# Node degrees by a search in the sorted targets instead of one-hot products, in a four-layer graph network

**Trace summary.** One profiled execution on the slowest core, in us unless ns is written; L12 is line 12 of the kernel. 1 busy time (PEld: TensorE's weight loads), 2 busy tenths in 40 slices (PEclk: granted clock), 3 DMA queues, 4 the chain that ended last, 5 costly groups with the idle time before them and its releaser, 6 DMA issues. The chain is left out here.

```text
span 7807.8 us, 117490 instructions
## 1 busy us (share of the span) xinstructions
PE 4721.5 (60%) x26407; PEld 3515.9 (45%) x26407; DVE 4481.7 (57%) x13238; ACT 665.0 (9%) x1645; POOL 4507.1 (58%) x4785
## 2 busy tenths in 40 slices
PE   1367777622222245555546666673799999509965
PEld 0256666512222244455525555531455555307744
DVE  7733333352233245555557777757566666649967
ACT  0011111100000000000010000012011111101122
POOL 0067777657777767777727777710566666205631
PEclk9955555555555567777768888876555555559977
DMA  1032222235555545555525555512888898504420
GB/s 60 18 113 53 52 52 52 64 110 150 149 149 149 140 139 159 153 161 156 158 89 150 148 150 149 148 43 89 225 247 250 247 249 248 134 6 120 123 52 12
DMA packets 954095, 998.71 MB, mean 128 GB/s; under 512 B 402155, under 2 KB 715699, under 8 KB 953579
## 3 DMA queue, kind: packets, MB, share of 16 engines
q1 hardware_dynamic: 663683, 490.72, 23.8%
q0 software_dynamic: 173296, 438.96, 19.5%
q10 hardware_dynamic: 117024, 68.06, 2.8%
HBM read 816.09 MB, written 181.12 MB: 128 GB/s over the span
## 5 line engine op out<-in xcount | busy, mean ns | idle before, releaser
L1156 DVE TENSOR_SCALAR l_hot<-iota,rel 128x128 f32<-128x128 f32 x3328 | 773.2, 300 | 875.8 <-PE l_sums L1340 675.4
L1126 POOL DMA_INDIRECT l_ks<-kvm,l_idx x832 | 787.6, 947 | 441.0 <-issue 327.4
L1126 POOL DMA_INDIRECT l_msg<-hs,l_idx x832 | 845.6, 1016 | 291.9 <-issue 215.2
L1126 POOL DMA_INDIRECT l_xs<-x,l_idx x832 | 808.9, 972 | 348.7 <-issue 223.8
L1126 POOL DMA_INDIRECT l_kvs<-kv,l_idx x832 | 804.9, 967 | 283.3 <-issue 224.9
L801 POOL DMA_INDIRECT sorted_rows<-l_rows,l_to_i x832 | 806.9, 970 | 267.0 <-issue 223.1
L851 PE MATMUL l_q<-l_slab,l_pt 128*128 128x128 bf16 x2496 | 303.7, 311 | 771.4 <-DVE l_pt L747 765.0
L997 PE MATMUL l_backs<-l_low,l_back 128*128 128x128 f32 x2080 | 400.8, 352 | 561.1 <-DVE l_low L962 558.8
L2082 PE MATMUL l_q<-l_slab,l_pt 128*128 128x256 bf16 x2496 | 682.4, 412 | 0.0
L851 PEld LDWEIGHTS l_q<-l_slab,l_pt 128*128 128x128 bf16 x2496 | 249.0, 144 | 826.2 <-DVE l_pt L747 537.0
L997 PEld LDWEIGHTS l_backs<-l_low,l_back 128*128 128x128 f32 x2080 | 340.8, 249 | 618.0 <-DVE l_low L962 615.9
(11 more groups left out here) (395 smaller groups left out, 8602.7 us busy)
## 6 DMA issues: line engine op xcount, KB each, us to landing
l_ea<-in_ea SPq DMA_DIRECT2D x416, 256.0 KB
l_places<-rel_rows SPq DMA_DIRECT2D x624, 128.0 KB, 3.5
l_back<-sorted_rows SPq DMA_DIRECT2D x260, 264.0 KB, 3.4
v_rows<-l_ks ACTq DMA_DIRECT2D x208, 256.0 KB, 5.1
l_v<-v_rows SPq DMA_DIRECT2D x208, 256.0 KB
l_slab<-q_parts SPq DMA_DIRECT2D x416, 96.0 KB
l_slab<-x_parts SPq DMA_DIRECT2D x208, 96.0 KB, 3.4
l_slab<-m_parts SPq DMA_DIRECT2D x208, 96.0 KB
```

What stands on the lines that cost most here:

```text
L1126: return eng.indirect_dma_start(out=out, out_offset=None, in_=table, in_offset=bass.IndirectOffsetOnAxis(ap=idx, axis=0))
L1156: made = eng.tensor_scalar(hot[:, slot(b), k, :], net.iota[:, :], place, None, ALU.is_equal)
```

**Starting point.**

| What | Value |
|---|---|
| Median of 3 runs (lowest, highest) | 7813.6 us (7812.06, 7823.24) |
| The profiled execution: its time, its span | 7809.48 us, 7807.8 us |
| Busy over the span: PE, DVE, ACT, POOL | 60%, 57%, 9%, 58% |
| 143.1 to 328.0 us (the counting loop): DVE busy, PE busy, POOL busy | 184.48, 73.80, 0.00 of 184.90 us |
| Granted TensorE clock, 143.1 to 328.0 us | 1.00 |
| 336 to 364 us (first projection): PE busy, granted clock | 15.66 us, 1.00 |
| Granted TensorE clock, 364 to 400 us; 510 to 800 us | 0.67; 0.50 |
| Software DMA queue (indirect transfers), whole span | 438.96 MB in 19.5% of 16 engines' span |
| `x_row` load, from issue to landing | 16.4 us |

**Reference program.**

```python
# setup_inputs
_o = jnp.argsort(dst, stable=True)
src = src[_o]
dst = dst[_o]
...
# first layer
loop = jnp.arange(N, dtype=edge_index.dtype)
dst = jnp.concatenate([edge_index[1], loop])
deg = jax.ops.segment_sum(jnp.ones_like(dst, dtype=x.dtype), dst, num_segments=N)
dinv = deg ** (-0.5)
norm = dinv[src] * dinv[dst]
```

**Change tried.** The host passes a further view of the same sorted targets, `dst_units` (208 rows of 512). For each tile of 128 nodes, VectorE compares the greatest target of all 208 units with the node's number and adds up the hits. That gives the unit in which the node's last edge lies. 52 indirect loads then bring that unit's row of 512 targets to each node's partition (128 rows of 2 KB each), and 52 further comparisons with accumulation count the targets that are not above the node. The degree is the difference between this count and that of the node below, which two small matmuls shift by one node. The one-hot arrays and their products are gone. The loads signal on four semaphores, 13 loads each.

```diff
-                eng.dma_start(dst_i[:, :], dram["dst_tiles"]).then_inc(loaded, 16)
+                eng.dma_start(most[:, :], everywhere(net.ends[1], NU)).then_inc(loaded, 16)
                 eng.dma_start(x_row[:, :, :], dram["x"].rearrange("(t p) d -> p t d", p=P)).then_inc(brought, 16)
...
             @block.gpsimd
             def _(eng):
-                eng.memset(zero[:, :], 0.0).then_inc(zeroed, 1)
+                eng.iota(node[:, :], pattern=[[P, NT]], base=0, channel_multiplier=1,
+                         allow_small_or_imprecise_dtypes=True).then_inc(built, 1)
...
+                eng.wait_ge(dve, 4 + NT)
+                for t in range(NT):
+                    gather(eng, rows_i[:, t, :], dram["dst_units"], unit_i[:, t:t + 1]).then_inc(got[t // (NT // 4)], 16)
...
             @block.vector
...
-                for i in turns(eng, NU // R):
-                    for b in range(R):
-                        u = i * R + b
-                        eng.wait_ge(used[b], i)
-                        eng.tensor_tensor(hot_lo[:, b], bc(net.iota[:, :].unsqueeze(1), [P, K4, P]),
-                                          bc(lo[:, bass.ds(u * K4, K4)].unsqueeze(2), [P, K4, P]), ALU.is_equal).then_inc(hot[b], 1)
-                        eng.tensor_tensor(hot_hi[:, b], bc(net.iota[:, 0:NT].unsqueeze(1), [P, K4, NT]),
-                                          bc(hi[:, bass.ds(u * K4, K4)].unsqueeze(2), [P, K4, NT]), ALU.is_equal).then_inc(hot[b], 1)
-                eng.wait_ge(counted, 1)
...
+                for t in range(NT):
+                    steps.done(eng.tensor_scalar(below[:, :], most[:, :], node[:, t:t + 1], 0.0, ALU.is_le, ALU.add, accum_out=unit[:, t:t + 1]))
+                    steps.settle()
+                steps.done(eng.tensor_scalar(unit[:, :], unit[:, :], float(NU - 1), None, ALU.min))
+                steps.settle()
+                steps.done(eng.tensor_copy(unit_i[:, :], unit[:, :]))
+                for t in range(NT):
+                    if t % (NT // 4) == 0:
+                        eng.wait_ge(got[t // (NT // 4)], 16 * (NT // 4))
+                    steps.done(eng.tensor_scalar(same[:, :], rows_i[:, t, :], node[:, t:t + 1], 0.0, ALU.is_le, ALU.add, accum_out=upto[:, t + 1:t + 2]))
+                    steps.settle()
+                steps.done(eng.scalar_tensor_tensor(out=upto[:, 1:NT + 1], in0=unit[:, :], scalar=float(UNIT), in1=upto[:, 1:NT + 1],
+                                                    op0=ALU.mult, op1=ALU.add))
...
             @block.tensor
...
-                for i in turns(eng, NU // R):
-                    for b in range(R):
-                        eng.wait_ge(hot[b], i * 2 + 2)
-                        for k in range(K4):
-                            mm = eng.matmul(counts[:, :], hot_lo[:, b, k, :], hot_hi[:, b, k, :], start=False,
-                                            stop=False, skip_group_check=True)
-                        mm.then_inc(used[b], 1)
...
+                eng.wait_ge(dve, 5 + 2 * NT)
+                eng.matmul(shifted[:, :], down[:, :], upto[:, 1:NT + 1], start=True, stop=False)
+                eng.matmul(shifted[:, :], corner[:, :], upto[:, 0:NT], start=False, stop=True).then_inc(moved, 1)
```

More of the change, by code:

```diff
@@ L636, in setup_degrees @@
     with n:
[L638 to L644, removed]
-        deg = n.sb("deg", [P, NT])
[L646 to L650, removed]
+        most = n.sb("most", [P, NU])
+        node = n.sb("node", [P, NT])
+        below = n.sb("below", [P, NU])
+        unit, upto = n.sb("unit", [P, NT]), n.sb("upto", [P, NT + 1])
+        unit_i = n.sb("unit_i", [P, NT], I32)
+        rows_i = n.sb("rows_i", [P, NT, UNIT], I32)
+        same = n.sb("same", [P, UNIT])
+        deg = n.sb("deg", [P, NT])
+        down, corner = n.sb("down", [P, P]), n.sb("corner", [P, P])
+        shifted = n.ps("shifted", [P, NT])
+        loaded, built, dve, moved, rooted, brought = (n.sem(x) for x in ("loaded", "built", "dve", "moved", "rooted", "brought"))
+        got = n.gather_sems("got", 4)
         with nc.Block() as block:
@@ L659, in _ @@
             def _(eng):
-                eng.memset(zero[:, :], 0.0).then_inc(zeroed, 1)
+                eng.iota(node[:, :], pattern=[[P, NT]], base=0, channel_multiplier=1,
+                         allow_small_or_imprecise_dtypes=True).then_inc(built, 1)
+                eng.memset(down[:, :], 0.0).then_inc(built, 1)
+                eng.memset(corner[:, :], 0.0).then_inc(built, 1)
+                eng.wait_ge(built, 3)
+                eng.affine_select(out=down[:, :], in_=down[:, :], compare_op=ALU.not_equal, fill=1.0,
+                                  base=-1, pattern=[[1, P]], channel_multiplier=-1).then_inc(built, 1)
@@ L662, in _ @@
+                eng.affine_select(out=corner[:, :], in_=corner[:, :], compare_op=ALU.not_equal, fill=1.0,
+                                  base=P - 1, pattern=[[P, P]], channel_multiplier=-1).then_inc(built, 1)
+                eng.wait_ge(dve, 4 + NT)
+                for t in range(NT):
+                    gather(eng, rows_i[:, t, :], dram["dst_units"], unit_i[:, t:t + 1]).then_inc(got[t // (NT // 4)], 16)
             @block.vector
             def _(eng):
+                steps = Steps(eng, dve)
@@ L664, in _ @@
+                steps.done(eng.memset(upto[:, :], 0.0))
+                steps.done(eng.memset(unit[:, :], 0.0))
+                steps.settle()
                 eng.wait_ge(loaded, 16)
-                steps = Steps(eng, dve)
-                steps.done(eng.tensor_scalar(hi_i[:, :], dst_i[:, :], 7, None, ALU.logical_shift_right))
-                steps.done(eng.tensor_scalar(lo_i[:, :], dst_i[:, :], P - 1, None, ALU.bitwise_and))
-                steps.settle()
-                steps.done(eng.tensor_copy(hi[:, :], hi_i[:, :]))
@@ L670, in _ @@
-                steps.done(eng.tensor_copy(lo[:, :], lo_i[:, :]))
-                steps.settle()
-                for i in turns(eng, NU // R):
-                    for b in range(R):
-                        u = i * R + b
-                        eng.wait_ge(used[b], i)
-                        eng.tensor_tensor(hot_lo[:, b], bc(net.iota[:, :].unsqueeze(1), [P, K4, P]),
-                                          bc(lo[:, bass.ds(u * K4, K4)].unsqueeze(2), [P, K4, P]), ALU.is_equal).then_inc(hot[b], 1)
-                        eng.tensor_tensor(hot_hi[:, b], bc(net.iota[:, 0:NT].unsqueeze(1), [P, K4, NT]),
-                                          bc(hi[:, bass.ds(u * K4, K4)].unsqueeze(2), [P, K4, NT]), ALU.is_equal).then_inc(hot[b], 1)
@@ L680, in _ @@
-                eng.wait_ge(counted, 1)
-                steps.done(eng.tensor_scalar(deg[:, :], counts[:, :], 1.0, None, ALU.add))
+                eng.wait_ge(built, 1)
+                for t in range(NT):
+                    steps.done(eng.tensor_scalar(below[:, :], most[:, :], node[:, t:t + 1], 0.0, ALU.is_le, ALU.add, accum_out=unit[:, t:t + 1]))
+                    steps.settle()
+                steps.done(eng.tensor_scalar(unit[:, :], unit[:, :], float(NU - 1), None, ALU.min))
+                steps.settle()
@@ L683, in _ @@
+                steps.settle()
+                assert steps.n == 5 + 2 * NT, steps.n
+                eng.wait_ge(moved, 1)
+                steps.done(eng.tensor_tensor(deg[:, :], upto[:, 1:NT + 1], shifted[:, :], ALU.subtract))
+                steps.settle()
+                steps.done(eng.tensor_scalar(deg[:, :], deg[:, :], 1.0, None, ALU.add))
                 eng.wait_ge(rooted, 1)
@@ L687, in _ @@
             def _(eng):
-                eng.wait_ge(dve, 5)
+                eng.wait_ge(dve, 7 + 2 * NT)
                 eng.activation(deg[:, :], deg[:, :], ACT.Sqrt).then_inc(rooted, 1)
@@ L692, in _ @@
             def _(eng):
-                eng.wait_ge(zeroed, 1)
-                eng.matmul(counts[:, :], zero[:, :], zero[:, 0:NT], start=True, stop=False, skip_group_check=True)
-                for i in turns(eng, NU // R):
-                    for b in range(R):
-                        eng.wait_ge(hot[b], i * 2 + 2)
-                        for k in range(K4):
-                            mm = eng.matmul(counts[:, :], hot_lo[:, b, k, :], hot_hi[:, b, k, :], start=False,
-                                            stop=False, skip_group_check=True)
-                        mm.then_inc(used[b], 1)
-                eng.matmul(counts[:, :], zero[:, :], zero[:, 0:NT], start=False, stop=True, skip_group_check=True).then_inc(counted, 1)
+                eng.wait_ge(built, 5)
+                eng.wait_ge(dve, 5 + 2 * NT)
+                eng.matmul(shifted[:, :], down[:, :], upto[:, 1:NT + 1], start=True, stop=False)
+                eng.matmul(shifted[:, :], corner[:, :], upto[:, 0:NT], start=False, stop=True).then_inc(moved, 1)
 def look_up_units(net, eng, i, n=TV):
@@ L2660 @@
         "dst_turned": by_tile(dst)[0].reshape(NU, UNIT),
+        "dst_units": dst.reshape(NU, UNIT),
```

**Predicted.** The degree stage, alone on the chip, was bound by VectorE before and paced by GpSimd's load issue after. Its pieces sum to 103 us against 188.5, a gain of 85, less 4 for the projection: 7733 us, in 7714 to 7758.

**Outcome.** New time over old: 0.9882, so faster.

The changed kernel took 7731.96 us in the median of 4 runs (7714.87 to 7734.76), against 7818.42 us for 4 runs of the kernel before: a ratio of 0.9882 with a 95% interval of 0.987 to 0.9894. The profiled execution took 7714.87 us, with a span of 7712.9 us.

What follows compares the result with a forecast made beforehand.

Steps and rivals of the forecast that it cites:

- the degree stage is alone on the chip: Degree stage: no layer work runs before its block ends, so the kernel loses what it loses, 85 us.
- a slower projection: Projection behind the stage: at half the clock after TensorE's idleness, its 15.7 us of matmuls could double; 4 us taken.
- 52 comparisons over 208 elements: Start of the new degree stage: VectorE comparisons at 0.41 us each with readout, 21.5 us.
- Issue of 52 loads: Degree stage, after the search: GpSimd issues an indirect load every 0.96 + 0.30 = 1.26 us, 65.5 us.
- Landing of the last load: Degree stage, end of the loads: the last load lands 3.1 us behind its issue.
- Last 13 comparisons over 512 elements: Degree stage, behind the loads: 0.73 us each, the only second comparisons not hidden under loads, 9.5 us.
- Shift, root, reciprocal: Tail of the degree stage: these operations add about 3 us.
- The issue sets the pace of the loads: Degree stage's indirect loads: 256 KB want 0.9 us at 288 GB/s, so the 1.26 us issue sets the pace.
- The feared chain of landings: Degree stage's loads: each waits for the previous landing, 52 take 208 us, kernel near 7871 us; slower given 0.03.

Runs made afterwards that it cites:

- second measurement: The changed kernel timed again, beside the kernel before and the one-hot count cut to 29 turns: 7727.24 us against 7811.22 us for the kernel before, ratio 0.989.

**Why the prediction was right, and where it was off.**

The prediction said that the degree stage is alone on the chip, so that whatever it loses in length the kernel loses; that the new stage takes 103 us where the old one took 188.5; and that 4 us are given back by a slower projection: 7733 us. Measured were 7732.0 us.

**The main cause is the length of the stage.** From its first DMA issue to the clearing behind it, it went from 193.6 to 112.3 us, 81.3 us less, and the total fell by 86.5 us in the first and 84.0 us in the second measurement. A shorter stage alone is enough for a fall of that size: the old one-hot count run for 29 of its 52 turns, which leaves the targets of the other turns uncounted and makes the old stage 111.9 us long, took 81.6 us less than the kernel before, and run for 26 turns, 92.6 us shorter as a stage, it took 92.7 us less. Before, VectorE's one-hot writes filled 184.5 of the loop's 184.9 us and TensorE's 73.8 us were hidden beneath; to take both away was worth VectorE's time only.

**Piece by piece**, from the first operation behind the load (forecast, then measured):

| Piece | Forecast us | Measured us |
|---|---|---|
| 52 comparisons over 208 elements | 21.5 | 24.6 (138.77 to 163.38) |
| Limit and conversion of the unit numbers | no term | 0.7 (to 164.07) |
| Issue of 52 loads | 65.5 | 65.3 |
| Landing of the last load | 3.1 | 4.0 |
| Last 13 comparisons over 512 elements | 9.5 | 10.3 |
| Shift, root, reciprocal | 3 | 2.8 |
| Sum (measured: 138.77 to 246.41) | 103 | 107.6 |

The mis-sized term is the search: its 52 comparisons were put at 21.5 us and took 24.6 us. The forecast gave a comparison over 208 elements 0.37 us and the readout of its sum 0.04 us. The readout was right, as the next comparison starts 0.04 us behind the end of the one before; the comparison itself took 429 ns. The 0.37 us had been worked out from the 1020 ns of a comparison over 832 elements with a slope of 1.04 ns an element, drawn from the two one-hot writes. That slope was too steep for this operation, whose own two sizes of the same type, 429 and 1020 ns at 208 and 832 elements, give 0.95 ns. The durations of the one-hot writes were not their pace either: the two add up to 1.04 us a unit, while the loop took 0.89 us a unit. The second comparisons, put at 0.73 us each, came every 0.79 us.

**The issue sets the pace of the loads: confirmed.** A load started every 1.26 us, as it did in an earlier stage of the kernel before, and with rows of half the bytes it still did, 957 against 956 ns each and 15.5 us of issue between them; the whole stage was then only 4.1 us shorter. The feared chain of landings, about 4 us a load because 128 partitions read the same few rows, did not come: a landing took 3.1 to 4.9 us, median 3.6, but the loads overlapped. The Trainium skill, page "DMA: Bandwidth & Descriptors", section "SWDGE vs HWDGE vs iDMA", says that for DMAs issued from GpSimd a program on that engine computes the descriptor bytes. A pace that is the same for rows of 1 KB and of 2 KB agrees with that; whether it follows the number of rows no run here shows, as every load of the stage brought 128.

**The slower projection came, but idleness does not explain it alone.** The forecast took 4 us because TensorE would be idle. The projection got 3.3 us longer (51.2 to 54.5 us), as its matmuls stayed slow, 2.07 us for eight in place of 1.16, for 15.9 us and not for 4.5. A slow start it had before as well, although TensorE had then counted until 10 us ahead of it. With TensorE kept busy in the new stage by matmuls that nobody reads, the projection took 51.7 us. But with the new stage lengthened by clearings on VectorE, TensorE was idle for 211 us and the projection still took 51.4 us. In the four traces in which TensorE worked through the stage the slow stretch lasted 3.9 to 4.8 us; of the four in which it was idle, three show 15.9 us and one 4.8 us. What ends the stretch was not settled, so it is luck that the forecast's 4 us, picked from a possible 15.7 us, came near the 3.3 us measured.

**Left open: 5 to 9 us.** The changed kernel's total fell by 8.5 us (first measurement) and 5.2 us (second) more than its stage and projection explain, and with the new stage lengthened by VectorE clearings the total was 7.4 us below what its stage and projection give; for the two shortened old counts sum and total agree to 0.5 us. The intervals of these comparisons are 13 to 26 us wide, single runs of the kernel before went from 7795.3 to 7824.6 us, and two traces of the changed kernel itself differ by 16 us between the same two points. But all three differences have the same sign, and one stretch, found by looking through the traces afterwards, separates them: from the clearing ahead of the second layer to that ahead of the third the five traces with the new stage took 2312.2 to 2314.9 us and the three with the old count, full or shortened, 2315.4 to 2321.2 us. That leans towards a small effect of the new stage on later ones; it is not shown, and no run names a mechanism.

That the forecast total was met to 1 us is in part chance: the stage came out 4.6 us longer than forecast, and the 5 to 9 us that nobody forecast made up for it. With the measured pieces the sum is 7813.6 - 80.9 + 3.3 = 7736.0 us, and the medians of the kernel before were 7809.8 to 7818.4 us from one measurement to the next.

**What to carry to other kernels.**

In a stage that runs alone, add up what follows one after the other there, and take the pace of each operation from rows of the same operation with its wait, not from another's slope. A chain of indirect loads with one index per partition costs GpSimd's issue for each, 1.26 us here for rows of 1 KB as of 2 KB, so it is the number of loads that has to be brought down. To judge a gain of 1% in a kernel of 8 ms, measure the stage in the trace as well as the total: here the stage repeated to 0.3 us while totals of the same program spread over 20 us and more.

**What the runs showed of the hardware.**

The profile's granted clock read 1.00 both where eight of the projection's matmuls took 1.16 us and where they took 2.07 us. A stretch of the kernel before with matmuls of 1.16 us for eight and one of the changed kernel with those of 2.07 us for eight, by window (busy us of PE, PEld, DVE, ACT and POOL, then the granted clock, the DMA share and GB/s):

```profile
346.00:351.00 5.00, 2.57 (x20) 2.33 (x21) 1.72 (x4) 1.63 (x5) 1.18 (x2) 1.00 0.21 59
```

```profile
262.00:267.00 5.00, 4.37 (x19) 3.57 (x18) 1.57 (x5) 1.85 (x5) 0.68 (x1) 1.00 0.29 80
```

Twenty matmuls took 2.57 us in the first and nineteen 4.37 us in the second, at the same granted clock, the upper of the two levels (2.4 GHz). In the edge loop of the kernel before, where the granted clock read 0.50, the lower level (1.2 GHz), eight matmuls of the same shape and type took 2.04 us, as long as at the start of the projection. The window and one such group of TensorE's timeline:

```profile
520.00:530.00 10.00, 8.11 (x36) 7.10 (x35) 4.12 (x12) 1.59 (x4) 7.56 (x9) 0.50 0.22 53
```

```profile
524.54 2.04 PE L1340 MATMUL l_sums<-l_hot,l_msg 128*128 128x128 f32 x8 [0.97 <-DMA l_msg<-hs,l_idx]
```

So the durations of the matmuls, and not that column, tell at which level TensorE began the projection: the lower one. The column read 1.00 over the first 100 us of the kernel before as well, with TensorE busy for 6.68 us of them. The Trainium skill, page "TensorE: Matmul & The Clock Gate", section "Part 1: The HAM clock gate", says that the throttled state is the default and that activity releases it, and warns that the recorded clock events can be unreliable. The slow start in each projection agrees with the first; the 1.00 beside durations 1.8 times as long agrees with the warning.
